# Layer 1 of a four-layer network: one variance for two norms, expert logits from the centred tile, and a denser deal of the convolution's steps

## The chip, the cores and the metric

The kernel runs on all 8 cores of one Trainium2 chip. Each core computes one sequence of the batch, with the same program and no exchange between cores. The metric is the device time of the slowest core in microseconds (us). TensorE, VectorE, ScalarE, GpSimd and SyncE run their own instruction streams and wait for each other on semaphores.

## The reference, cut to what matters

The network has four layers on a tile of 128 channels by 512 tokens. The change lies in layer 1. Its norm, its convolution branch and its mixture of experts compute this:

```
xn  = (x - mean) / sqrt(var + 1e-5)                  # the layer's own norm, per token
# branch 1: the convolution
h   = layer_norm(xn) * sc_w + sc_b                   # a norm of the normed tile
phase = (h @ phz_w + phz_b) * scale;  gate = silu(h @ fc_w + fc_b)
hh  = norm(real part of a decaying, turning running sum over tokens of h)
x1  = hh * gate + xn
x1 += silu(norm(x1) @ fc1 + b) @ fc2 + b
# branch 2: the soft mixture of 8 experts
cw  = softmax(xn @ w_router) * softmax(10 * xn @ w_gating), normalised over experts
y   = sum over e of (silu(xn @ w_gate[e]) * ((cw[e] * xn) @ w_up[e])) @ w_down[e]
x   = x + x1 + y
```

Beside both branches the stage prepares layer 2's weights: three blocks are rounded to a 4-bit floating format, in blocks of 16, and transposed.

## The kernel before, in words

Layer 1 is one stage, `layer1` (from L1394), between two barriers of all engines. Channels lie on the 128 partitions, tokens on the 512 columns, so a mean over channels is a product with a constant matrix on TensorE.

A norm (`Norm`, from L187) takes these steps: the mean product on TensorE, the subtraction on VectorE (L255), the square on ScalarE (L249), the per-token variance product (L231), a copy that adds the small constant (L262), the power -1/2 on GpSimd (L268), a product that spreads the factor over the channels (L239) and the multiplication on VectorE (L278, L280). The main norm works in two halves of 256 tokens. The convolution's first norm, `n1`, works on all 512 tokens and starts from the finished `xn`.

`SoftMixture` (L1217 on) has 32 products of each kind, one for each of 8 experts and 4 blocks of 128 hidden units. Step m is called below by its three parts: gate m (L1274, a matmul into one of two PSUM banks, followed by Silu m on ScalarE, L1333), up m (L1306, followed on VectorE by the product with the Silu, L1387, called hidden m here), and after four of them the down products (L1312). The step loop puts gate m+1 ahead of up m. Before each of the first eight steps stands a small product that spreads one expert's token weights (L1297), which VectorE multiplies with `xn` (L1380). The ring of expert weights has three slots, loaded by SyncE's queue (L1257). The token weights come from 21 small VectorE instructions (L1347 to L1369), four transposes (L1289) and a ScalarE copy (L1326).

`SpectralConv` (L1066 on) does its phase and running sums in chains of VectorE instructions (L1156 to L1199), then `n2`, `n3`, four fc1 products (L1106) with Silu (L1137), four accumulated fc2 products (L1111) and the last sums (L1212, L1213). `PrepareWeights` (L1487 on) is VectorE work too (L1461 to L1480), three blocks in six pieces each.

The order on each engine is fixed when the program is written. Each branch is a generator that yields after a step, and `take_turns` (L69) picks the lane with the smallest position divided by its rate. The rates are 1 for the convolution, 2 for the mixture and 1 for the preparation, which starts 2 positions late. Each engine deals out its own copy of this order; a wait inside a step holds everything behind it on that engine.

Of the kernel before, what the change touches and what calls it, by code (L numbers as in the profile page):

```python
# [186 lines left out]
class Norm:  # L187
# [119 lines left out]
    def gpsimd(self, pool):  # L307
        yield
        self.gpsimd_power(pool)
        yield  # L310
        yield

# [746 lines left out]
class MainNorm(Norm):  # L1059


    def __init__(self, k, s, bank2):
        super().__init__(k, s, "main", k.x[:, :], k.xn[:, :], s.psum("main_bank", [P, T])[:, :], bank2=bank2)


class SpectralConv:  # L1066
# [8 lines left out]
    def __init__(self, k, s, bank):  # L1075
        w, self.k = k.w, k
        sb = lambda n, sh=(P, T): s.sb(f"sc_{n}", list(sh))
        self.bank, self.bank2 = bank, s.psum("sc_bank2", [P, T])[:, :]
# [8 lines left out]
        self.n1 = Norm(k, s, "sc_n1", k.xn[:, :], k.h[:, :], bank, None, w("sc_w"), w("sc_b"))  # L1087
        self.n2 = Norm(k, s, "sc_n2", self.hh[:, :], self.hh[:, :], bank, (self.hh_out, 1), w("in_w"), w("in_b"))
        self.n3 = Norm(k, s, "sc_n3", self.x1[:, :], k.h[:, :], bank, (self.x1_out, 1), w("ffn_w"), w("ffn_b"))

    def tensor(self, pe):
        k, w = self.k, self.k.w
        yield from self.n1.tensor(pe)
        pe.wait_ge(self.n1.ready, self.n1.parts)
        pe.matmul(self.bank, w("phz_w"), k.h[:, :], start=True, stop=True).then_inc(self.ph_in, 1)
        pe.matmul(self.bank2, w("fc_w"), k.h[:, :], start=True, stop=True).then_inc(self.fc_in, 1)
        for _ in range(8):
            yield
        yield from self.n2.tensor(pe)
# [13 lines left out]
        ins.then_inc(self.o_in, 1)  # L1113
        yield

    def scalar(self, act):
        w = self.k.w
        yield from self.n1.scalar(act)
# [23 lines left out]
    def gpsimd(self, pool):  # L1142
        yield from self.n1.gpsimd(pool)
        for _ in range(8):
            yield
        yield from self.n2.gpsimd(pool)
        yield
        yield from self.n3.gpsimd(pool)

    def vector(self, dve):  # L1150
# [3 lines left out]
        yield from self.n1.vector(dve)  # L1154
# [62 lines left out]
class SoftMixture:  # L1217
# [41 lines left out]
    def tensor_logits(self, pe):  # L1259

        for t in range(NT):
            ins = pe.matmul(self.y_ps[:, 2 * EXPERTS * t:2 * EXPERTS * (t + 1)], self.k.xn[:, t * P:(t + 1) * P],
                            self.k.w("choose"), start=True, stop=True)
        ins.then_inc(self.lg_in, 1)

# [11 lines left out]
    def tensor(self, pe):  # L1277
# [6 lines left out]
        self.tensor_gate(pe, 0)  # L1284
        self.tensor_gate(pe, 1)
        yield
# [3 lines left out]
        ins.then_inc(self.turned, 1)  # L1290
        yield
        pe.wait_ge(self.cw_t_out, 1)
        for m in range(EXPERTS * NF + self.LAG):
            if m < EXPERTS:
                if m:
                    pe.wait_ge(self.xs_out, m)
                pe.matmul(self.spread_ps, self.k.fold[:, m:m + 1].broadcast_to([self.ROWS, P]), self.cw_t[:, :],  # L1297
                          start=True, stop=True).then_inc(self.spread_in, 1)
            if m >= 1:
                self.tensor_gate(pe, m + 1)  # L1300
# [20 lines left out]

    def scalar(self, act):

        yield
# [3 lines left out]
        for m in range(EXPERTS * NF + self.LAG):  # L1328
            if m < EXPERTS * NF:
                act.wait_ge(self.g_in, m + 1)  # L1330
                if m >= 2:
                    act.wait_ge(self.hid_out, m - 1)
                act.activation(self.gate[:, m % 2, :], self.g_ps[m % 2][:, :], ACT.Silu).then_inc(self.gate_out, 1)  # L1333
# [7 lines left out]
    def weights(self, dve):  # L1341
# [3 lines left out]
        spread = lambda v: v.unsqueeze(3).broadcast_to([P, 2, NT, EXPERTS])  # L1345
        dve.wait_ge(self.lg_in, 1)
        done(dve.tensor_scalar(lg[:, 0, :, :], self.lg_ps[:, 0, :, :], 1.0, None, ALU.mult))  # L1347
        done(dve.tensor_scalar(lg[:, 1, :, :], self.lg_ps[:, 1, :, :], 10.0, None, ALU.mult))
# [22 lines left out]

    def vector(self, dve):

        k, done = self.k, self.done
        yield
        yield
        for m in range(EXPERTS * NF + self.LAG):
            if m < EXPERTS:
                dve.wait_ge(self.spread_in, m + 1)
                dve.tensor_tensor(self.xs[:, m, :], k.xn[:, :], self.spread_ps, ALU.mult).then_inc(self.xs_out, 1)  # L1380
# [13 lines left out]
def layer1(k):  # L1394

    nc = k.nc
    with Stage(nc) as s:
        sc_bank = s.psum("sc_bank", [P, T])[:, :]
        norm = MainNorm(k, s, sc_bank)
        conv, mix = SpectralConv(k, s, sc_bank), SoftMixture(k, s, norm.banks[0])  # L1400
        prep = PrepareWeights(k, s, norm.banks[0], mix)
        with nc.Block() as block:
# [5 lines left out]
            def _(pe):  # L1408
                k.need(pe, "later")
                for _ in norm.tensor(pe):  # L1410
                    pass
                pe.wait_ge(norm.ready, norm.parts)
                mix.tensor_logits(pe)
                take_turns((conv.tensor(pe), 1, .5), (mix.tensor(pe), 2, .5), (prep.tensor(pe), 1, 2))

            @block.scalar
            def _(act):
                k.need(act, "later")
                for _ in norm.scalar(act):
                    pass  # L1420
                mix.scalar_softmax(act)
                prep.scalar_exponents(act)
                take_turns((conv.scalar(act), 1, .5), (mix.scalar(act), 2, .5), (prep.scalar(act), 1, 2))

            @block.gpsimd
            def _(pool):
                for _ in norm.gpsimd(pool):
                    pass
# [4 lines left out]
            def _(dve):  # L1433
                k.need(dve, "later")
                mix.vector_constants(dve)
                for _ in norm.vector(dve):
                    pass
                for _ in mix.weights(dve):
                    pass
                take_turns((conv.vector(dve), 1, .5), (mix.vector(dve), 2, .5), (prep.vector(dve), 1, 2))  # L1440
# [1166 lines left out]
```

## Time and profile before

| what | value |
|---|---|
| median of 2 runs | 701.64 us (697.67 and 705.62) |
| the profiled execution: time, and span of its slowest core | 695.68 us, 693.9 us |
| spans of the eight cores | 691.4 to 693.9 us |
| TensorE busy over the span | 566.5 us, 82% |
| VectorE busy | 507.2 us, 73% |
| ScalarE busy | 341.0 us, 49% |
| GpSimd busy | 280.8 us, 40% |
| layer 1, first matmul to last VectorE instruction (core 7) | 286.3 to 408.4 us |

Times in the rows are microseconds from the start of the span of core 7, the slowest. A timeline row gives the start, the duration, the engine, the line of the kernel, what is written from what is read, the count of merged instructions, and in brackets the idle time before it with what ended it. An fp32 matmul shows as two records (x2). Ends of matmuls are modelled and overlap the next start, so spacings are read from start to start.

### The profile page before, as it was taken

The page shows a single profiled execution, that of the slowest core. Times are in us where ns is not written, and L with a number is a line of the kernel's source. Part 1 is how long each engine was busy: PE and PEld are TensorE (multiplying, and loading weights), DVE is VectorE, ACT ScalarE, POOL GpSimd, SP SyncE. Part 2 cuts the span into 40 slices and gives each one's busy share as a digit, 9 for nine tenths or more (in the row PEclk, how much of TensorE's full clock was granted, in tenths as well). Part 3 has the DMA queues.
Part 4 walks back from the last instruction along what each step waited for, and adds up shares of the span by engine and source line. Part 5 has one row for each costly group of instructions (what it writes and reads, how often), then busy time and mean ns, then how long its engine had stood idle before and what let it go on. Part 6 is the DMA issues. An engine that isn't in the chain of part 4 may idle for free. (4 is left out here: it accounts for less than half of the span.)

```text
span 693.9 us, 6827 instructions; the slowest of 8 cores (691.4 to 693.9 us)
## 1 busy us (share of the span) xinstructions
PE 566.5 (82%) x1761; PEld 263.2 (38%) x1761; DVE 507.2 (73%) x994; ACT 341.0 (49%) x712; POOL 280.8 (40%) x266
## 2 busy tenths in 40 slices
PE   3977797879889887789999979974898387788776
PEld 2444443424444433444445443333452033233322
DVE  3899886666767884468685625959437879999995
ACT  0437788464467994142322126551235966745530
POOL 0472344326934453000000002410001489998995
PEclk9999887788975999789999988995859579988988
DMA  8940002221131223411211000000300234232220
GB/s 254 354 145 0 1 17 53 53 47 23 39 67 33 39 57 67 134 35 47 91 45 46 0 1 0 0 1 1 121 0 3 63 60 121 69 124 55 61 56 15
DMA packets 43270, 41.64 MB, mean 60 GB/s; under 512 B 35776, under 2 KB 36032, under 8 KB 42592
## 3 DMA queue, kind: packets, MB, share of 16 engines
q1 hardware_dynamic: 43232, 41.21, 21.7%
q8 instruction: 15, 0.25, 0.2%
q14 instruction: 23, 0.19, 0.1%
HBM read 32.48 MB, written 0.33 MB: 47 GB/s over the span
## 5 line engine op out<-in xcount | busy, mean ns | idle before, releaser
L2149 DVE TENSOR_TENSOR_SCAN s_ss_st<-s_ss_da,s_banks 128x512 f32<-128x512 f32 x64 | 74.6, 1208 | 1.1
L541 POOL TENSOR_SCALAR s_exps<-s_exps,s_inv 128x512 bf16<-128x512 bf16 x64 | 45.2, 714 | 60.1 <-DVE s_inv L611 60.0
L853 POOL TENSOR_TENSOR s_loc_work<-s_loc_work,s_loc_tot 128x384 f32<-128x384 f32 x32 | 27.9, 872 | 49.7 <-DVE s_loc_tot L987 49.7
L594 DVE TENSOR_SCALAR_CACHE_REDUCE s_scores<-s_att_s 128x512 bf16<-128x512 f32 x64 | 43.5, 680 | 4.1 <-PE s_att_s L486 3.1
L2286 PE MATMUL s_banks<-s_hid,s_experts 128*128 128x512 f32 x64 | 34.0, 657 | 11.9 <-DVE s_norm_cen L2348 11.9
L517 ACT ACTIVATE s_exps<-s_scores 128x512 bf16<-128x512 bf16 x64 | 39.9, 623 | 7.4 <-DVE s_scores L597 7.3
L2185 POOL TENSOR_TENSOR s_ss_hc<-s_ss_st,s_ss_cs 128x512 f32<-128x512 f32 x32 | 40.7, 1272 | 7.0 <-DVE s_ss_st L2149 6.8
L268 POOL TENSOR_TENSOR s_sc_n_rstd<-s_sc_n_var,held_pack 128x4 f32<-128x4 f32 x3 | 3.0, 1006 | 99.6 <-DVE s_sc_n_var L262 99.6
L527 ACT ACTIVATE s_junk_act<-s_exps 128x512 bf16<-128x512 bf16 x64 | 39.7, 620 | 0.1
L1387 DVE TENSOR_TENSOR s_hid<-s_gate,s_u_ps 128x512 f32<-128x512 f32 x32 | 22.0, 686 | 24.0 <-PE s_u_ps L1306 21.0
L2190 POOL TENSOR_TENSOR s_ss_hc<-s_ss_st,s_ss_cs 128x512 f32<-128x512 f32 x31 | 39.4, 1271 | 0.0
L1999 PE MATMUL s_banks<-s_ss_hc,held_pack 128*128 128x512 f32 x64 | 35.4, 637 | 2.2 <-POOL s_ss_hc L2190 1.5
L2278 PE MATMUL s_banks<-xn,s_experts 128*128 128x512 f32 x64 | 34.4, 673 | 1.9 <-ACT s_hid L2315 1.9
L2315 ACT ACTIVATE s_hid<-s_banks,held_pack 128x512 f32<-128x512 f32 x32 | 21.9, 688 | 28.4 <-PE s_banks L2278 28.4
L1333 ACT ACTIVATE s_gate<-s_g_ps 128x512 f32<-128x512 f32 x32 | 18.4, 595 | 35.5 <-PE s_g_ps L1274 32.0
L1274 PE MATMUL s_g_ps<-xn,s_experts 128*128 128x512 f32 x64 | 35.0, 633 | 0.0
L1306 PE MATMUL s_u_ps<-s_weighted_x,s_experts 128*128 128x512 f32 x64 | 33.3, 602 | 0.8 <-DVE s_weighted_x L1380 0.8
L843 POOL TENSOR_TENSOR s_loc_rn<-s_loc_ss,held_pack 128x8 f32<-128x8 f32 x16 | 27.7, 1729 | 12.7 <-DVE s_loc_ss L938 12.7
L486 PE MATMUL s_att_s<-s_att_k,s_att_q 64*128 64x512 bf16 x64 | 25.9, 419 | 7.0 <-DVE s_scores L594 4.5
L509 ACT ACTIVATE s_rot<-s_att_s 128x512 bf16<-128x512 f32 x32 | 17.4, 596 | 28.6 <-PE s_att_s L447 27.0
L773 PE MATMUL s_loc_bank<-s_loc_k,s_loc_q 64*128 64x192 f32 x128 | 25.2, 438 | 7.5 <-DVE s_loc_work L979 6.6
L897 ACT ACTIVATE s_loc_work<-s_loc_work,s_loc_nm 128x192 f32<-128x192 f32 x64 | 28.4, 449 | 2.5 <-DVE s_loc_nm L983 2.3
(456 smaller groups left out, 1383.8 us busy)
## 6 DMA issues: line engine op xcount, KB each, us to landing
s_ss_cs<-held_c SPq DMA_DIRECT2D x32, 256.0 KB, 4.2
s_experts<-in_moe SPq DMA_DIRECT2D x8, 768.0 KB, 4.4
held_pack<-in_pack SPq DMA_DIRECT2D x1, 4947.5 KB, 41.2
s_experts<-in_moe SPq DMA_DIRECT2D x8, 512.0 KB, 6.0
held_pack_early<-in_pack_early SPq DMA_DIRECT2D x1, 3050.0 KB, 27.0
held_pack_early<-in_pack_early SPq DMA_DIRECT2D x1, 1357.0 KB, 9.2
held_packb<-in_packb SPq DMA_DIRECT2D x1, 1320.2 KB, 14.3
held_pack_early<-in_pack_early SPq DMA_DIRECT2D x1, 1024.0 KB, 17.2
```

The lines of the kernel that those rows point to most:

```text
L517: act.activation(self.ex[:, u % self.EXPS, :], self.sc[:, u % self.SCORES, :], ACT.Exp).then_inc(self.e_ready, 1)
L527: act.activation(self.junk_act[:, :], self.ex[:, u % self.EXPS, :], ACT.Copy, accum_out=self.stat(self.tot, u)).then_inc(self.summed_act, 1)
L541: pool.tensor_scalar(row, row, self.stat(self.inv, u), 1.0, ALU.mult, ALU.mult).then_inc(self.scaled, 1)
L594: dve.tensor_scalar(row, self.s_ps[u % 2][:, :], 1.0, MASKED, ALU.mult, ALU.max, accum_out=top).then_inc(self.s_copied, 1)
L1274: pe.matmul(self.g_ps[m % 2][:, :], self.ring[:, e % self.SLOTS, n * P:(n + 1) * P], self.k.xn[:, :], start=True, stop=True).then_inc(self ...
L1306: pe.matmul(self.u_ps[m % 2][:, :], self.ring[:, e % S, DFF + n * P:DFF + (n + 1) * P], self.xs[:, e, :], start=True, stop=True).then_inc( ...
L1999: pe.matmul(y, w("ident"), self.hc[:, j % self.HCS, 1, :], start=False, stop=(n == N_STATE - 1)).then_inc(self.ysum, 1)
L2149: dve.tensor_tensor_scan(self.st[:, r, c, way], self.da[:, u % self.DEEP, c, way], self.dbu[:, c, way], 0.0, ALU.mult, ALU.add).then_inc(s ...
L2185: pool.tensor_tensor(self.hc[:, h, 0, :], self.st[:, r, 0, :], row, ALU.mult).then_inc(self.hc0_out, 1)
L2190: pool.tensor_tensor(self.hc[:, h, 1, :], self.st[:, r, 1, :], row, ALU.mult).then_inc(self.hc1_out, 1)
L2278: pe.matmul(self.h_ps[m % 2], self.ring[:, e % S, n * P:(n + 1) * P], k.xn[:, :], start=True, stop=True).then_inc(self.h_in, 1)
L2286: ins = pe.matmul(self.y_ps, self.ring[:, e % S, DFF + c * P:DFF + (c + 1) * P], self.hid[:, e % self.PAIR, c, :], start=(c == 0), stop=(c ...
```

## The change

A new class, `NormPair`, takes the place of the main norm and of `n1`. It computes mean, centred tile and variance once. From the variance v it makes two factors: (v + eps)^-1/2 for `xn`, and (v(1 + eps) + eps^2)^-1/2, which takes the centred tile straight to the convolution's normed tile. The first is computed in two halves and spread into the banks of the mean; the second in one piece and spread later into the convolution's second bank. The expert logits are a product of the centred tile, and VectorE multiplies them by the per-token factor. The mixture's order moves: gates 0, 1 and 2 come before the turns begin, gate m+2 stands ahead of up m instead of gate m+1, and Silu m+1 stands in ScalarE's step m. The convolution loses its three yields for `n1`, and its rate goes from 1 to 1.25 on TensorE, ScalarE and VectorE.

```diff
+class NormPair:
+    def tensor_var(self, pe):
+        for p, bank in enumerate(self.banks):
+            pe.matmul(bank[:, self.cut(p)], self.k.w("mean"), self.k.x[:, self.cut(p)], ...).then_inc(self.mean_ready, 1)
+        ...                                     # per-token variance as in Norm
+    def gpsimd_power(self, pool):
+        for p in range(2):                      # first = "outer", 2 columns each
+            pool.wait_ge(self.copied[first], p + 1)
+            pool.tensor_tensor(self.rstd[first][:, cols], self.var[first][:, cols], ..., ALU.pow)
+        pool.wait_ge(self.copied[second], 2)    # second = "inner", 4 columns
+        pool.tensor_tensor(self.rstd[second][:, :], self.var[second][:, :], ..., ALU.pow)
+    def vector_var(self, dve):
+        ...
+            for n in self.order:
+                times, plus = (1.0 + self.EPS, self.EPS * self.EPS) if n == "inner" else (1.0, self.EPS)
+                dve.tensor_scalar(self.var[n][:, cols], bank[:, cols], times, plus, ALU.mult, ALU.add)
+    def vector_hidden(self, dve, banks, gain, bias):
+        for p, bank in enumerate(banks):
+            dve.tensor_tensor(h, self.cen[:, self.cut(p)], bank[:, self.cut(p)], ALU.mult)
+            dve.tensor_scalar(h, h, gain, bias, ALU.mult, ALU.add)
 class SpectralConv:
     def tensor(self, pe):
-        yield from self.n1.tensor(pe)
-        pe.wait_ge(self.n1.ready, self.n1.parts)
+        pe.wait_ge(self.pair.h_ready, 2)
 class SoftMixture:
     def tensor(self, pe):
-        self.tensor_gate(pe, 0)
-        self.tensor_gate(pe, 1)
-        yield
         pe.wait_ge(self.parts_out, 1)
         (four transposes)
-        yield
         pe.wait_ge(self.cw_t_out, 1)
+        self.tensor_spread(pe, 0)
+        yield
         for m in range(EXPERTS * NF + self.LAG):
-            if m < EXPERTS: ...                 # spread product m
+            if 1 <= m < EXPERTS: ...            # spread product m
             if m >= 1:
-                self.tensor_gate(pe, m + 1)
+                self.tensor_gate(pe, m + 2)
     def scalar(self, act):
-        yield
+        self.scalar_gate(act, 0)
         act.wait_ge(self.turned, 1)
         act.activation(self.cw_t[:, :], ..., ACT.Copy)
         yield
         for m in range(EXPERTS * NF + self.LAG):
-            (Silu m)
+            self.scalar_gate(act, m + 1)
     def weights(self, dve, pair):
-        done(dve.tensor_scalar(lg[:, 0, :, :], self.lg_ps[:, 0, :, :], 1.0, None, ALU.mult))
-        done(dve.tensor_scalar(lg[:, 1, :, :], self.lg_ps[:, 1, :, :], 10.0, None, ALU.mult))
+        dve.wait_ge(pair.powered["outer"], 2)
+        done(dve.tensor_tensor(lg[:, 0, :, :], self.lg_ps[:, 0, :, :], per_token, ALU.mult))
+        done(dve.scalar_tensor_tensor(lg[:, 1, :, :], self.lg_ps[:, 1, :, :], 10.0, per_token, ALU.mult, ALU.mult))
     def vector(self, dve):
-        yield
+        self.weigh(dve, 0)
         yield
 def layer1(k):
             def _(pe):
-                (main norm), mix.tensor_logits(pe)
-                take_turns((conv.tensor(pe), 1, .5), (mix.tensor(pe), 2, .5), (prep.tensor(pe), 1, 2))
+                pair.tensor_var(pe)
+                mix.tensor_logits(pe, pair.cen)
+                pair.tensor_first(pe)
+                pe.wait_ge(pair.ready, 2)
+                mix.tensor_gate(pe, 0)
+                mix.tensor_gate(pe, 1)
+                pair.tensor_second(pe)
+                mix.tensor_gate(pe, 2)
+                take_turns((conv.tensor(pe), 1.25, .5), (mix.tensor(pe), 2, .5), (prep.tensor(pe), 1, 2))
             def _(dve):
+                pair.vector_var(dve)
+                weights = mix.weights(dve, pair)
+                next(weights)                   # up to the shifted logits
+                pair.vector_normed(dve, pair.banks)
+                (the rest of the weights)
+                pair.vector_hidden(dve, pair.late, k.w("sc_w"), k.w("sc_b"))
+                take_turns((conv.vector(dve), 1.25, .5), (mix.vector(dve), 2, .5), (prep.vector(dve), 1, 2))
```

## Rows read from the trace of the kernel before

**Rows 1.** Windows: stretch, its length, busy us and count by engine, clock, DMA

```profile
318.00:340.00 22.00, 22.00 (x53) 9.69 (x52) 16.98 (x38) 5.55 (x11) 0.00 (x0) 1.00 0.23 73
```

**Rows 2.** Timeline of TensorE, the gates, the token weights and up 0

```profile
294.40 3.32 PE L1274 MATMUL s_g_ps<-xn,s_experts 128*128 128x512 f32 x4
297.56 1.02 PE L224 MATMUL s_sc_bank<-xn,held_pack 128*128 128x512 f32 x2
299.53 0.64 PE L1289 MATMUL s_y_ps<-held_pack,s_cw_parts 128*96 128x128 f32 x4 [0.95 <-DVE s_cw_parts L1369]
301.27 0.39 PE L1297 MATMUL s_main_bank<-s_cw_t,fold 96*128 96x512 bf16 x1 [1.10 <-ACT s_cw_t L1326]
302.44 1.12 PE L1306 MATMUL s_u_ps<-s_weighted_x,s_experts 128*128 128x512 f32 x2 [0.78 <-DVE s_weighted_x L1380]
```

**Rows 3.** Timeline of ScalarE, the copy that TensorE waits for

```profile
300.64 0.57 ACT L1326 ACTIVATE s_cw_t<-s_y_ps 96x512 bf16<-96x512 f32 x1
```

**Rows 4.** Timeline of TensorE in the mixture's steps

```profile
318.59 3.60 PE L1312 MATMUL s_y_ps<-s_hid,s_experts 128*128 128x512 f32 x8
322.02 0.38 PE L1297 MATMUL s_main_bank<-s_cw_t,fold 96*128 96x512 bf16 x1
322.24 1.02 PE L1274 MATMUL s_g_ps<-xn,s_experts 128*128 128x512 f32 x2
...
333.62 1.02 PE L1306 MATMUL s_u_ps<-s_weighted_x,s_experts 128*128 128x512 f32 x2
334.48 1.02 PE L1274 MATMUL s_g_ps<-xn,s_experts 128*128 128x512 f32 x2
```

**Rows 5.** Timelines of VectorE (two rows) and ScalarE: from up to hidden to Silu

```profile
326.53 0.68 DVE L1387 TENSOR_TENSOR s_hid<-s_gate,s_u_ps 128x512 f32<-128x512 f32 x1
334.74 0.69 DVE L1387 TENSOR_TENSOR s_hid<-s_gate,s_u_ps 128x512 f32<-128x512 f32 x1 [2.05 <-PE s_u_ps L1306]
327.30 0.60 ACT L1333 ACTIVATE s_gate<-s_g_ps 128x512 f32<-128x512 f32 x1 [1.04 <-DVE s_hid L1387]
```

**Rows 6.** Timeline of VectorE: first instruction of five pieces, and what follows each

```profile
308.62 0.55 DVE L1461 TENSOR_REDUCE s_pw_sc<-s_pw_a 128x24 f32<-128x384 f32 x1
...
309.75 0.69 DVE L1380 TENSOR_TENSOR s_weighted_x<-xn,s_main_bank 128x512 f32<-128x512 f32 x1
...
316.00 0.81 DVE L1156 TENSOR_SCALAR s_sc_p<-s_sc_bank,held_pack 128x512 f32<-128x512 f32 x1 [0.17 <-PE s_sc_bank L1095]
...
318.42 0.69 DVE L1380 TENSOR_TENSOR s_weighted_x<-xn,s_main_bank 128x512 f32<-128x512 f32 x1
...
324.77 0.21 DVE L1164 TENSOR_SCALAR s_sc_start<-s_sc_start 128x1 f32<-128x1 f32 x2
...
325.93 0.68 DVE L1380 TENSOR_TENSOR s_weighted_x<-xn,s_main_bank 128x512 f32<-128x512 f32 x1
...
329.30 0.42 DVE L1176 TENSOR_SCALAR s_sc_turns<-s_sc_phi 128x512 f32<-128x512 f32 x1
...
330.94 0.69 DVE L1387 TENSOR_TENSOR s_hid<-s_gate,s_u_ps 128x512 f32<-128x512 f32 x1
...
349.52 0.15 DVE L1187 TENSOR_TENSOR s_sc_start<-held_pack,s_sc_start 128x1 f32<-128x1 f32 x1
...
353.37 0.69 DVE L1387 TENSOR_TENSOR s_hid<-s_gate,s_u_ps 128x512 f32<-128x512 f32 x1
```

**Rows 7.** VectorE's groups by line in the mixture, mean ns second to last

```profile
L1477 DVE SCALAR_TENSOR_TENSOR s_pw_c<-s_pw_a,s_pw_c 128x384 f32<-128x384 f32 (+1 forms) x6 | 3.3, 545 | 0.1
```

**Rows 8.** Timelines of TensorE and VectorE at the stage's end

```profile
394.53 3.60 PE L1312 MATMUL s_y_ps<-s_hid,s_experts 128*128 128x512 f32 x8
...
403.14 3.70 PE L1111 MATMUL s_sc_bank<-s_sc_hid,held_pack 128*128 128x512 f32 x8 [0.78 <-ACT s_sc_hid L1137]
407.75 0.69 DVE L1213 TENSOR_TENSOR x<-x,s_sc_x 128x512 f32<-128x512 f32 x1
```

**Rows 9.** Windows, columns as in rows 1, where the clock is low

```profile
304.00:306.00 2.00, 2.00 (x7) 1.39 (x7) 1.20 (x3) 0.54 (x2) 1.01 (x1) 0.50 0.00 0
```

More of the change, by code:

```diff
@@ L1117, in scalar @@
         w = self.k.w
-        yield from self.n1.scalar(act)
         act.wait_ge(self.fc_in, 1)
@@ L1290, in tensor @@
         ins.then_inc(self.turned, 1)
+        pe.wait_ge(self.cw_t_out, 1)
+        self.tensor_spread(pe, 0)
         yield
-        pe.wait_ge(self.cw_t_out, 1)
         for m in range(EXPERTS * NF + self.LAG):
[L1294 to L1298, printed above, removed]
+            if 1 <= m < EXPERTS:
+                pe.wait_ge(self.xs_out, m)
+                self.tensor_spread(pe, m)
             if m >= 1:
-                self.tensor_gate(pe, m + 1)
+                self.tensor_gate(pe, m + 2)
             if m < EXPERTS * NF:
@@ L1320, in scalar_softmax, with scalar_gate @@
         act.activation(self.lg[:, :, :, :], self.lg[:, :, :, :], ACT.Exp).then_inc(self.ex_out, 1)
+    def scalar_gate(self, act, m):
+        if m < EXPERTS * NF:
+            act.wait_ge(self.g_in, m + 1)
+            if m >= 2:
+                act.wait_ge(self.hid_out, m - 1)
+            act.activation(self.gate[:, m % 2, :], self.g_ps[m % 2][:, :], ACT.Silu).then_inc(self.gate_out, 1)
     def scalar(self, act):
-        yield
+        self.scalar_gate(act, 0)
         act.wait_ge(self.turned, 1)
@@ L1339, in vector_constants, with weights @@
         dve.tensor_copy(self.k.fold[:, :], self.k.w("fold")[0:self.ROWS, :]).then_inc(self.fold_ready, 1)
-    def weights(self, dve):
+    def weights(self, dve, pair):
         done = Chain(dve, self.dve_done)
@@ L1397, in layer1 @@
     with Stage(nc) as s:
[L1398 to L1401, printed above, removed]
+        main_bank, sc_bank, sc_bank2 = (s.psum(n, [P, T])[:, :] for n in ("main_bank", "sc_bank", "sc_bank2"))
+        buffers = tuple(s.sb(f"main_{n}", [P, T])[:, :] for n in ("cen", "sq"))
+        pair = NormPair(k, s, [main_bank, sc_bank], [sc_bank2, sc_bank2], buffers, k.h[:, :], False)
+        conv, mix = SpectralConv(k, s, sc_bank, sc_bank2, pair), SoftMixture(k, s, main_bank)
+        prep = PrepareWeights(k, s, main_bank, mix)
         with nc.Block() as block:
@@ L1418, in _ @@
                 k.need(act, "later")
-                for _ in norm.scalar(act):
-                    pass
+                pair.scalar_square(act)
                 mix.scalar_softmax(act)
                 prep.scalar_exponents(act)
-                take_turns((conv.scalar(act), 1, .5), (mix.scalar(act), 2, .5), (prep.scalar(act), 1, 2))
+                take_turns((conv.scalar(act), 1.25, .5), (mix.scalar(act), 2, .5), (prep.scalar(act), 1, 2))
             @block.gpsimd
             def _(pool):
-                for _ in norm.gpsimd(pool):
-                    pass
+                pair.gpsimd_power(pool)
                 for _ in conv.gpsimd(pool):
@@ L1435, in _ @@
                 mix.vector_constants(dve)
-                for _ in norm.vector(dve):
-                    pass
-                for _ in mix.weights(dve):
-                    pass
-                take_turns((conv.vector(dve), 1, .5), (mix.vector(dve), 2, .5), (prep.vector(dve), 1, 2))
+                pair.vector_var(dve)
+                weights = mix.weights(dve, pair)
+                next(weights)
+                pair.vector_normed(dve, pair.banks)
+                for _ in weights:
+                    pass
+                dve.wait_ge(pair.spread["inner"], 2)
+                pair.vector_hidden(dve, pair.late, k.w("sc_w"), k.w("sc_b"))
+                take_turns((conv.vector(dve), 1.25, .5), (mix.vector(dve), 2, .5), (prep.vector(dve), 1, 2))
 def magnitude_and_sign(act, a, sign, x, ready, before):
```

105 lines of the change are left out of this document (82 added, 23 removed).

## The prediction, made before the changed kernel was seen

> **What bounds the kernel now.** I read the page's 40 slices first, to see which engine is full in which part, then windows over layer 1, then the timelines of each engine there. In the mixture's steps TensorE is busy the whole stretch at the full clock, VectorE 77% of it [rows 1]. The reader is to see that a product starts as soon as the one before has been fed: gate and up start 0.86 us apart, eight down records take 3.43, a spread product 0.22 [rows 4]. TensorE's queue sets the time there, and VectorE's pieces of up to 3.85 us hide behind it [rows 6]. At both ends of the stage it is otherwise. At the start TensorE waits for token weights (0.95), for ScalarE's copy (1.10) and for VectorE (0.78) before up 0 starts at 302.44 [rows 2]. At the end the last down products are fed until 398.0, and then fc1, fc2 and the last sums take until 408.44, 10.3 us after the last down's modelled end at 398.13, with no mixture work beside them [rows 8].
>
> **The start.** The second norm's mean no longer follows the gates; in its place stands the inner spread, eight 128-column records, which I price at 1.0 us, double the four transposes' feed of about 0.5. What stands ahead of it barely moves: logits go first, the outer spread after them, and VectorE's two multiplications and two of its weight instructions change places. So the gates start near 294.4 as before, and take 3.3 at the slow clock [rows 2]. Then: inner spread from 297.5, gate 2 from 298.5, transposes from 299.4 (the token weights, done before 299.5 already now, are some 1.6 earlier and no longer waited for), ScalarE's copy from 300.1 to 300.7 [rows 3], the first expert's spread (0.39), the phase and gate products of the convolution (1.72, two pairs as in rows 4). Up 0 starts at 302.8, against 302.44 [rows 2]. GpSimd's third power and VectorE's two more copies lie beside the logits and cost nothing; if TensorE reached the inner spread first they would cost one power, some 1 us. SyncE's queue issues the same loads in the same order; expert 3's slot still comes free at the first down products, long before its gate, now one step earlier. The table load for Silu moves ahead of ScalarE's copy, into its idle time.
>
> **TensorE's work behind that point.** 32 ups and 29 gates at 0.86 make 52.5; 8 downs at 3.43 make 27.4; 7 spreads 1.5; three matrix steps each of n2 and n3, each taken as 0.86, 5.1; fc1 3.4 and fc2, which now comes before the last down, 3.4 [rows 4, 8]; two sets of transposes 0.7. With the last one's drain of 0.2 that is 94.2. Today the same count without fc1 and fc2, but with the rest of n1, the phase and gate products and gate 2, gives 91.5 where the trace shows 95.7 (302.44 to 398.13), so 4.2 is waits and slow clock today.
>
> **The waits that come in.** This is where I expect the change to lose. Gate j may start when Silu j-2 is done, and that Silu waits for hidden j-4, whose buffer it overwrites; this holds before and after. From the start of an up to its hidden is 1.12 us (333.62 to 334.74), hidden to Silu 0.77 (326.53 to 327.30), a Silu takes 0.60, with 0.05 to TensorE: 2.54 in all [rows 4, 5]. Between up j-4 and gate j stand today four products, so the gate comes 4.30 after that up and VectorE may be 1.76 late. In the new order there are two, 2.58, and VectorE may be 0.04 late. Every piece of convolution or preparation that stands between two hiddens, and that no down products cover, now reaches TensorE. I dealt the turns out with the new rates and followed the four queues with the durations of the rows:
> - Gate 3 waits for Silu 1, which stands behind the copy and the convolution's Silu: 0.65.
> - Spread 2 needs VectorE's second weighted tile, behind phase and scan (2.42), hidden 0 and the small angles (1.2) [rows 6]: 1.15.
> - Spread 4: hidden 2, then turns (1.6) and a preparation piece (1.1) stand ahead of the third tile: 2.4.
> - Gate 11 waits for hidden 7, behind a 1.55 preparation piece (half of it hidden): 0.8.
> - Gate 13 waits for hidden 9, behind 1.55 of preparation and 3.85 of running sum; one set of downs covers most: 1.35.
> - Gate 15 waits for hidden 11, behind the second sum (about 3.5) and two compares (1.1) [rows 6, 7]: 1.55.
> - Gate 22, behind ScalarE's square for n3: 0.6.
> - The last downs: fc2 stands ahead of ups 30 and 31, and VectorE waits for it with hidden 30 behind. After fc2 come the last sums (1.5), hidden 30, 1.5 of preparation, hidden 31: TensorE waits 2.95.
>
> Together 11.45. Each is a difference of two chains of rows, good to perhaps 0.5, and they are not independent.
>
> **The new tail.** Once the downs have ended: the sum into x (0.8), four compares and multiplications of the last preparation block (2.2, from the mean of 0.545 in rows 7), three transposes and three copies (1.3, estimated from the four transposes and the copy in rows 2, 3). That is 4.3, against 10.3.
>
> **The sum.** 302.8 + 94.2 + 11.45 + 4.3 = 412.75 against 408.44: 4.3 us longer. By parts: the start costs 0.4, fc1 and fc2 put 6.9 into the middle and the new waits 11.45, while 4.2 of products leave it (ahead of up 0, or with n1), 4.2 of old waits go, and the tail gives back 6.0. The profiled execution took 695.68, which makes 700.0. The two other runs were 697.67 and 705.62, 2.0 and 9.9 above it; I add 1 for the lower one and forecast 701, which stands against 697 of such runs rather than against the median of 701.64.
>
> **Rivals.** (A) The waits stay hidden and the stage gets shorter. If the step loop loses only the 4.2 it loses today, the sum is 302.8 + 94.2 + 4.2 + 4.3 = 405.5, 2.9 shorter; with no wait at all 7.1 shorter, the most that the change can bring (1%). For it: TensorE shows no gap in rows 1 with the same VectorE pieces; against it: that rests on the 1.76 of slack, which the order gives away. 694 to 698, chance 0.28. The Trainium skill, page Perfetto Trace Analysis, section Optimization Strategy, says that regimes bound by different engines may gain from being interleaved, which is what laying fc1 and fc2 among the experts does; by that rule alone the result would be this rival.
>
> (B) The new gaps drop TensorE's clock. In the trace the clock falls to one half in 304 to 306 [rows 9], after the three waits of rows 2; it is at one half when the gates take 3.32 for what takes 1.72 later [rows 2, 4]. The gap before spread 4 (2.4) and the sparse stretch before it could bring one more such spell, and the end another. A spell as long as the gates' 3.3 [rows 2], or three times that, costs half its length where TensorE sets the pace, so 1.7 to 5 each: 702 to 709, chance 0.22. It decides once a spell falls in a stretch without waits. More than 2% slower, 14 us, would take some 20 us of slow clock beyond the sum, or that with misses in all waits: 0.04 of it. The Trainium skill, page TensorE: Matmul & The Clock Gate, Part 1, states that the gate has two levels and that recent activity sets it; rows 9 agree (0.50).
>
> (C) The order does not do what it says: the second power or the hidden tile is late, and the convolution's products hold TensorE ahead of up 0. VectorE needs two halves of 0.4 and 0.3 each from 298.7, so 300.3, against a first use at 301.1: 0.8 of slack. If it is missed by 1 to 2, everything behind moves: 702 to 704, chance 0.06.
>
> The forecast itself (699 to 703) has 0.44.
>
> **Range and chances.** The lower end takes in most of A, the upper most of B: 692.5 to 708. 2% of the time, 14 us, is about what a measurement of this kernel can tell from no change, and more than the change can bring: faster 0.02, within 0.94, slower 0.04.
>
> **What would show it.** Right: up 0 near 302.8; gates with idle time ended by ScalarE's Silu, itself waiting for hidden, some 4 us in three or four places; spreads 2 and 4 waiting for the weighted tile; a VectorE wait of about 6 us for fc2; a gap of 3 us before the last downs; 4.3 from them to the stage's end. Wrong: TensorE without gaps between 303 and 400 (then A), a clock of 0.5 in a window between 310 and 400 (then B), or an idle TensorE ahead of the phase product (then C). The other layers' times should not move.

## The result and the profile after

The changed kernel takes 701.76 us (median of 43 runs) against 697.36 for the kernel before (median of 42 runs beside it). Every ratio leaves out the disturbed runs, in which some cores had a lower clock than the others, and of experiment 5's profile only its undisturbed cores 4 to 7 are read. The ratio to before is 1.0073, with a 95% interval of 1.0064 to 1.0083: the change makes the kernel some 5.1 us slower. Of the two runs of before that stood ahead of the prediction (median 701.64), one (697.67) lies at what 42 runs put the kernel at, 697.4, and the other (705.62) well above it.

The page of the changed kernel, whose profiled execution took 702.97 us on its slowest core (core 3), shows as much work as before, in a longer span:

```profile
span 701.2 us, 6808 instructions; the slowest of 8 cores (694.7 to 701.2 us)
...
PE 566.8 (81%) x1751; PEld 261.7 (37%) x1751; DVE 507.4 (72%) x996; ACT 340.8 (49%) x711; POOL 281.1 (40%) x266
```

Below, a layer's time on a core is counted from its first mean product to that of the next layer (the last one's to the end of the span). Layer 1 took 123.1 us before on seven of the eight cores, 130.1 after on six and 129.7 on the other two: 7.0 us more. Layer 2 took 86.9 in both on most cores, layer 3 197.5 to 198.4 before on seven cores and 197.2 to 198.2 after on seven.

The timeline of TensorE in layer 1 of the changed kernel, with every product up to the last downs that it waited for, answers [rows 2, 4] (L1372 is the gate, L1400 the up, L1406 the down, L1361 the spread of an expert's weights):

```profile
300.92 0.39 PE L1361 MATMUL s_main_bank<-s_cw_t,fold 96*128 96x512 bf16 x1 [0.68 <-ACT s_cw_t L1428]
...
302.87 1.02 PE L1400 MATMUL s_u_ps<-s_weighted_x,s_experts 128*128 128x512 f32 x2
...
304.30 1.12 PE L1372 MATMUL s_g_ps<-xn,s_experts 128*128 128x512 f32 x2 [0.19 <-ACT s_gate L1422]
...
307.13 0.39 PE L1361 MATMUL s_main_bank<-s_cw_t,fold 96*128 96x512 bf16 x1 [0.85 <-DVE s_weighted_x L1475]
...
313.41 0.39 PE L1361 MATMUL s_main_bank<-s_cw_t,fold 96*128 96x512 bf16 x1 [2.23 <-DVE s_weighted_x L1475]
...
314.50 1.68 PE L1400 MATMUL s_u_ps<-s_weighted_x,s_experts 128*128 128x512 f32 x2
...
316.39 1.90 PE L1372 MATMUL s_g_ps<-xn,s_experts 128*128 128x512 f32 x2
...
328.76 1.13 PE L1372 MATMUL s_g_ps<-xn,s_experts 128*128 128x512 f32 x2 [0.59 <-ACT s_gate L1422]
...
336.91 1.12 PE L1372 MATMUL s_g_ps<-xn,s_experts 128*128 128x512 f32 x2 [1.02 <-ACT s_gate L1422]
...
342.79 1.12 PE L1372 MATMUL s_g_ps<-xn,s_experts 128*128 128x512 f32 x2 [1.32 <-ACT s_gate L1422]
...
365.12 1.13 PE L1372 MATMUL s_g_ps<-xn,s_experts 128*128 128x512 f32 x2 [0.21 <-ACT s_gate L1422]
...
406.23 5.40 PE L1406 MATMUL s_y_ps<-s_hid,s_experts 128*128 128x512 f32 x8 [2.67 <-DVE s_hid L1491]
```

Two things are to be seen. The gaps stand where the prediction put them, and each is a little shorter than it said. And two stretches run at the slow clock, each behind a wait (of 2.23 and 2.67) and with no wait inside: the gate at 316.39 takes 1.90 where the others take 1.02, and the last downs take 5.40 where [rows 4] have 3.60. The windows say the same (the column after the five engines is the granted clock):

```profile
312.00:314.00 2.00, 0.59 (x2) 0.40 (x3) 1.90 (x6) 0.00 (x0) 0.00 (x0) 1.00 0.00 0
...
316.00:318.00 2.00, 2.00 (x4) 0.97 (x3) 1.72 (x4) 0.60 (x1) 0.00 (x0) 0.50 0.00 0
...
404.00:406.00 2.00, 0.00 (x0) 0.00 (x0) 1.90 (x5) 0.00 (x0) 0.00 (x0) 1.00 0.00 0
...
408.00:410.00 2.00, 2.00 (x3) 0.66 (x2) 0.00 (x0) 0.00 (x0) 0.00 (x0) 0.50 0.00 0
```

What VectorE did ahead of the last downs, in its own timeline: it stood 6.12 us for fc2, and hiddens 30 and 31 (L1491) came behind the last sums and a preparation piece.

```profile
401.88 0.75 DVE L1305 SCALAR_TENSOR_TENSOR s_sc_x<-s_sc_bank,held_pack,s_sc_x 128x512 f32<-128x512 f32 x1 [6.12 <-PE s_sc_bank L1207]
402.66 0.69 DVE L1306 TENSOR_TENSOR x<-x,s_sc_x 128x512 f32<-128x512 f32 x1
403.39 0.69 DVE L1491 TENSOR_TENSOR s_hid<-s_gate,s_u_ps 128x512 f32<-128x512 f32 x1
403.99 0.34 DVE L1579 TENSOR_SCALAR s_pw_c<-s_pw_a 128x352 f32<-128x352 f32 x1
404.36 1.08 DVE L1581 SCALAR_TENSOR_TENSOR s_pw_c<-s_pw_a,s_pw_c 128x352 f32<-128x352 f32 x2
405.48 0.69 DVE L1491 TENSOR_TENSOR s_hid<-s_gate,s_u_ps 128x512 f32<-128x512 f32 x1
```

### The profile page after: what moved, and what is told of

Read it like the earlier page. It is cut to its first block and busy times, and to the rows that moved or that the text cites. A ratio compares the mean times of both kernels' runs of the same rounds, so it can differ in the third digit from the quotient of the medians.

```text
span 701.2 us, 6808 instructions; the slowest of 8 cores (694.7 to 701.2 us)
## 1 busy us (share of the span) xinstructions
PE 566.8 (81%) x1751; PEld 261.7 (37%) x1751; DVE 507.4 (72%) x996; ACT 340.8 (49%) x711; POOL 281.1 (40%) x266
## 5 line engine op out<-in xcount | busy, mean ns | idle before, releaser
L1372 PE MATMUL s_g_ps<-xn,s_experts 128*128 128x512 f32 x64 | 35.7, 645 | 3.8 <-ACT s_gate L1422 3.3
L1491 DVE TENSOR_TENSOR s_hid<-s_gate,s_u_ps 128x512 f32<-128x512 f32 x32 | 21.8, 686 | 22.6 <-PE s_u_ps L1400 22.4
L1400 PE MATMUL s_u_ps<-s_weighted_x,s_experts 128*128 128x512 f32 x64 | 33.2, 603 | 0.0
L1406 PE MATMUL s_y_ps<-s_hid,s_experts 128*128 128x512 f32 x64 | 30.6, 623 | 2.7 <-DVE s_hid L1491 2.7
L948 POOL TENSOR_TENSOR s_loc_rn<-s_loc_ss,held_pack 128x8 f32<-128x8 f32 x16 | 27.7, 1729 | 11.8 <-DVE s_loc_ss L1043 11.8
L268 POOL TENSOR_TENSOR s_main_rstd<-s_main_var,held_pack 128x2 f32<-128x2 f32 x4 | 2.8, 696 | 71.5 <-DVE s_main_var L262 71.5
```

Of the source, the lines that this page charges most:

```text
L1372: pe.matmul(self.g_ps[m % 2][:, :], self.ring[:, e % self.SLOTS, n * P:(n + 1) * P], self.k.xn[:, :], start=True, stop=True).then_inc(self ...
L1400: pe.matmul(self.u_ps[m % 2][:, :], self.ring[:, e % S, DFF + n * P:DFF + (n + 1) * P], self.xs[:, e, :], start=True, stop=True).then_inc( ...
```

## The experiments

The theories: (G) putting gate m+2 ahead of up m gives VectorE's slack away; (F) the convolution's rate of 1.25 puts fc2 in front of the last hiddens; (P) the pair of norms itself saves. The rival to G and F is (D), that VectorE has simply too much dealt into the mixture.

**1. One gate ahead.** The changed kernel with

```diff
-                self.tensor_gate(pe, m + 2)
+                self.tensor_gate(pe, m + 1)
...
-                mix.tensor_gate(pe, 2)          # ahead of the turns
```

> The changed kernel with one thing undone: gate m+1 (not m+2) ahead of up m, and no gate 2 before the turns. Theory G (the order of the gates gives away VectorE's slack): the gaps ended by a Silu that itself waits for a hidden (0.59, 1.02, 1.32 and 0.21 us in the changed kernel's trace) go, so 3 us less than the changed kernel; the gap of 2.7 ahead of the last downs stays, so still 1 to 2 us more than before (ratio 1.002 to 1.004). Rival D (VectorE has too much dealt into the mixture at the rate of 1.25, whatever the gates' order): the gaps move from the gates to the ups and the time stays within 1 us of the changed kernel (ratio 1.006 to 1.008). Rival W (the third gate ahead of the turns was worth something): slower than the changed kernel by the one product.

Measured: ratio to before 1.0037 (1.0011 to 1.0064); layer 1 took 126.4 us on most cores, 3.7 less than in the changed kernel. All gaps ended by a Silu are gone. On core 4, the slowest (its layer took 126.8), three waits inside the mixture are left after the first eight steps. Ahead of them stands the wait of 2.23 for the weighted tile, as in the changed kernel, but the up behind it takes 1.02 where it took 1.68:

```profile
316.48 0.39 PE L1361 MATMUL s_main_bank<-s_cw_t,fold 96*128 96x512 bf16 x1 [2.23 <-DVE s_weighted_x L1475]
...
317.57 1.02 PE L1400 MATMUL s_u_ps<-s_weighted_x,s_experts 128*128 128x512 f32 x2
...
337.69 1.10 PE L1400 MATMUL s_u_ps<-s_weighted_x,s_experts 128*128 128x512 f32 x2 [0.42 <-DVE s_hid L1491]
...
341.57 1.12 PE L224 MATMUL s_sc_bank<-s_sc_hh,held_pack 128*128 128x512 f32 x2 [1.07 <-DVE s_sc_hh L1292]
...
405.90 5.40 PE L1406 MATMUL s_y_ps<-s_hid,s_experts 128*128 128x512 f32 x8 [2.07 <-DVE s_hid L1491]
```

Four gaps of 3.14 us together became two of 1.49, so D is right only for the running sums. G holds, but not for all of the 3.7: the slow stretch behind spread 4 is gone too, on every core, and it was worth 1.7 (see Rival B below). The rest is 2.0 at the gates (1.65 of waits, and the drain of a product at each of two), 0.6 at the last downs, whose wait fell from 2.67 to 2.07, and 0.5 lost in the first steps, where spread 2 waits 1.31 instead of 0.85.

**2. A third buffer for the Silu.** The changed kernel's order, and

```diff
-  s.sb("gate", [P, 2, T])  ...  self.gate[:, m % 2, :]
+  s.sb("gate", [P, 3, T])  ...  self.gate[:, m % 3, :]
-            if m >= 2:
-                act.wait_ge(self.hid_out, m - 1)
+            if m >= 3:
+                act.wait_ge(self.hid_out, m - 2)
```

> The changed kernel with its order untouched, but a third buffer for the Silu's result, so that Silu m waits for hidden m-3 instead of m-2. Theory G says that this wait and no other carries VectorE's lateness to the gates: the same four gaps go or shrink to what the ups then wait for (up m still needs hidden m-2, 1.5 us later in the queue): 2 to 3 us less than the changed kernel, ratio to before 1.003 to 1.004. Rival D: no change against the changed kernel, since the ups stop at the same hidden.

Measured: ratio 1.0032 (1.0010 to 1.0054), layer 1 126.6 us on seven cores: 3.5 less, nearly as much as the other order gave. The gaps at 11, 13 and 15 shrank to an up's 0.43 and the n2 mean's 1.06; gate 22's 0.21 is left, which is ScalarE's square. So the wait that carried VectorE's lateness to the gates is the one that frees the Silu's buffer, shown from two sides. In time it was worth 1.5 here: the last downs start 117.9 us into the layer instead of 119.4. The other 2.0 are slow clock that did not fall at the layer's end. The last downs on this run's slowest core:

```profile
403.17 3.70 PE L1406 MATMUL s_y_ps<-s_hid,s_experts 128*128 128x512 f32 x8 [2.67 <-DVE s_hid L1491]
```

The same gap of 2.67 stands in front, yet they run at the full clock (3.70 against 5.40), which gives 1.7, and the three transposes after them give 0.3. The gap alone does not decide the clock.

**3. fc2 behind the last ups.** The changed kernel with one more empty turn ahead of fc2 and of the last sums:

```diff
+        yield
         pe.wait_ge(self.hid_out, NF)            # fc2 follows
...
-        for n in range(NF):
+        for n in range(NF + 1):
             yield
         dve.wait_ge(self.o_in, 1)
```

> The changed kernel with one more empty turn ahead of fc2 on TensorE and ahead of the last sums on VectorE: fc2 then stands behind ups 30 and 31 and before the last downs. Theory F (VectorE stands waiting for fc2 with hiddens 30 and 31 behind it): the gap of 2.67 us before the last downs goes, 2.7 less than the changed kernel; if the slow clock in the last downs (5.40 where the others take 3.60) came from that gap, 1.8 more, 4.5 in all: ratio to before 1.001 to 1.003. Rival: the gap moves to the convolution's last sums, which then end after the mixture's: no gain.

Measured: ratio 0.9996 (0.9978 to 1.0013); layer 1 took 125.3 us or 125.4 on five cores (4.8 less than changed) and 123.7 to 123.9 on three. The layer gained what was expected, the whole a little more. TensorE and VectorE of core 4:

```profile
310.91 0.39 PE L1362 MATMUL s_main_bank<-s_cw_t,fold 96*128 96x512 bf16 x1 [2.23 <-DVE s_weighted_x L1476]
...
312.00 1.68 PE L1401 MATMUL s_u_ps<-s_weighted_x,s_experts 128*128 128x512 f32 x2
...
395.75 1.88 PE L1401 MATMUL s_u_ps<-s_weighted_x,s_experts 128*128 128x512 f32 x4
397.46 3.60 PE L1208 MATMUL s_sc_bank<-s_sc_hid,held_pack 128*128 128x512 f32 x8
400.90 3.60 PE L1407 MATMUL s_y_ps<-s_hid,s_experts 128*128 128x512 f32 x8
```

```profile
398.90 0.69 DVE L1492 TENSOR_TENSOR s_hid<-s_gate,s_u_ps 128x512 f32<-128x512 f32 x1
401.10 0.75 DVE L1306 SCALAR_TENSOR_TENSOR s_sc_x<-s_sc_bank,held_pack,s_sc_x 128x512 f32<-128x512 f32 x1 [1.51 <-PE s_sc_bank L1208]
```

No gap is left, and the last sums are done beside the last downs. F holds: one place in VectorE's order was worth 2.7 us of waiting, and 1.8 of slow clock in the last downs went with it. The 1.5 to 1.7 that the three shorter cores have more is the slow stretch behind spread 4. On core 2, one of them, the same wait stands in front and the up runs at the full clock:

```profile
310.50 0.39 PE L1362 MATMUL s_main_bank<-s_cw_t,fold 96*128 96x512 bf16 x1 [2.23 <-DVE s_weighted_x L1476]
...
311.58 1.02 PE L1401 MATMUL s_u_ps<-s_weighted_x,s_experts 128*128 128x512 f32 x2
```

**4. The pair alone.** The new norms and logits, with the old order, old rates and three empty turns in the place of the old norm's (shown for TensorE; ScalarE's and VectorE's lanes get the same, and gates, Silus and spreads stand as before):

```diff
-                take_turns((conv.tensor(pe), 1.25, .5), ...)
+                take_turns((conv.tensor(pe), 1, .5), ...)
+        for _ in range(3):
+            yield
         pe.wait_ge(self.pair.h_ready, 2)
```

> The kernel before with the two norms replaced by the pair and the logits from the centred tile, but with the old deal: rates 1, 2, 1, three empty turns where the old first norm stood, gates 0 and 1 first and gate m+1 ahead of up m. Theory P (the pair itself saves, the deal loses): TensorE drops one mean product (0.86) and one set of variance products (0.8), up 0 comes about 0.9 earlier, so 1.5 to 2.5 us less than before, ratio 0.9965 to 0.998. Rival: the pair's chain (third power, four half-width VectorE instructions ahead of the turns) costs what it saves, ratio 1.000 within 0.001, or costs more, above 1.

Measured: ratio 0.9899 (0.9877 to 0.9922), 7 us faster than before. Both my theory's size and the rival miss: the gain is some three times what I expected. Layer 1 takes 118.3 to 118.5 us on six cores (119.9 on two), 4.8 less than before. On core 7, whose layer starts at 284.41:

```profile
292.11 3.54 PE L1378 MATMUL s_g_ps<-xn,s_experts 128*128 128x512 f32 x4 [0.51 <-DVE xn L414]
295.48 1.05 PE L349 MATMUL s_sc_bank<-held_pack,s_pair_rstd_inner 128*128 128x128 f32 x8
296.37 0.60 PE L1391 MATMUL s_y_ps<-held_pack,s_cw_parts 128*96 128x128 f32 x4
...
298.88 1.12 PE L1407 MATMUL s_u_ps<-s_weighted_x,s_experts 128*128 128x512 f32 x2 [0.83 <-DVE s_weighted_x L1482]
...
387.93 3.60 PE L1413 MATMUL s_y_ps<-s_hid,s_experts 128*128 128x512 f32 x8
```

Up 0 starts 14.47 us into the layer (before: 302.44 - 286.27 = 16.17), since the token weights are done earlier and the transposes wait for nothing; that is 1.7. The last downs end at 107.12 (before 111.86), which adds 3.0: the variance products and the spread of `n1` (1.7) are gone from between, and so is the slow stretch of [rows 9], in which gate 2 and up 1 lost 1.2. The tail of 11.2 is unchanged. I had priced two products and 0.9 at the start, and forgot the waits and the slow stretch that the norm stood in. The other 2 us of the gain lie in the later layers (below).

**5. Both edits.** One gate ahead, and fc2 behind the last ups.

> The changed kernel with both edits of the first two theories: gate m+1 ahead of up m, and fc2 behind the last ups. If the two losses are separate, their gains add: the stage takes 130.1 - 3.8 - 4.8 = 121.5 us from its first matmul to the next stage's, and the ratio to before is 0.997 to 0.999. Rival (one hides the other): not below 124 us, ratio 1.000 or more. It should stay above the pair with the old deal (118.4), since the two waits for the weighted tile (1.3 and 2.2) are left.

Measured: ratio 1.0001 (0.9977 to 1.0025), where 0.997 to 0.999 was expected; layer 1 122.3 to 122.4 us on cores 4 to 7, 7.8 less than the changed kernel. The two gains add (3.7 and 4.8 make 8.5) but for 0.7, and 0.6 of that was counted in both: the last downs' wait, which experiment 1 cut from 2.67 to 2.07 and experiment 3 removed. Of the 7.8 some 3.5 is slow clock (1.7 behind spread 4, 1.8 in the last downs).

**6. Rate 1.** The first experiment's kernel with the convolution's rate at 1 on the three engines (`, 1.25, .5)` becomes `, 1, .5)`).

> The changed kernel with gate m+1 ahead of up m and the convolution's rate back at 1, fc2 where that rate puts it, behind the mixture. Theory F says that the rate of 1.25 costs what it does because it puts fc2 in front of the last hiddens: without the gap of 2.1 to 2.7 and the slow last downs, but with part of the old tail (two fc1 products, fc2, last sums, some 8 us), 119 to 121 us of stage, ratio 0.993 to 0.996. Rival E (the early convolution steps, which come three turns sooner than before, are the loss): the waits for the weighted tile stay at 3.5 us together and the stage is above 121.

Measured: ratio 0.9935 (0.9896 to 0.9973), layer 1 118.55 us on seven cores. The rate alone is worth 7.8 us (126.4 to 118.55), 4.0 of which experiment 5 had by moving fc2 only (126.4 to 122.4); 3.8 is the density beyond that. The three missing turns cost nothing: the waits for the weighted tile are 0.29, 0.26 and 0.73, and the layer is as short as with the pair alone. So E falls, and it is the density, not the early start. The end of the mixture, of TensorE's timeline:

```profile
390.56 3.70 PE L1406 MATMUL s_y_ps<-s_hid,s_experts 128*128 128x512 f32 x8 [1.16 <-DVE s_hid L1491]
394.10 1.88 PE L1202 MATMUL s_sc_bank<-h,held_pack 128*128 128x512 f32 x4
396.75 3.70 PE L1207 MATMUL s_sc_bank<-s_sc_hid,held_pack 128*128 128x512 f32 x8 [0.78 <-ACT s_sc_hid L1232]
```

**7. Faster preparation.** The kernel with both edits, with `(prep, 1.25, 3)` for `(prep, 1, 2)`.

> As the run with both edits, and the preparation at a rate of 1.25 that starts 3 positions late instead of 1 and 2, so that its last pieces come before the last downs. If the tail of preparation behind the last downs (2.2 us of VectorE, 0.5 of transposes, 0.6 of copies) is on the path, the stage is 3 us shorter than in the run with both edits, 118.5, ratio 0.993 to 0.995. Rival: VectorE is too full, and its later pieces make TensorE wait for hiddens: no gain or a loss.

Measured: ratio 0.9934 (0.9900 to 0.9967), layer 1 120.9 to 121.0 us on six cores, 1.4 less where I had expected 3. The n2 mean's wait grew from 1.07 to 2.19, and behind it the preparation's first transposes, now early, hold TensorE 0.66 on core 0. On the other seven cores the clock falls at once behind the mean's wait: from the mean to the next up (335.19 to 339.03 on core 1) it takes 3.84 us, where the full clock with that wait of 0.66 makes 2.98, so 0.9 of the missing gain is slow clock. The ratio looks better than that, because the later layers took 4.7 us less than before's on four of the cores.

**8. The pair with a dense end.** The fourth experiment's kernel with a convolution rate of 1.4, fc2 behind up 31, and preparation as above.

> The pair with the old order of gates and three empty turns at the head of the convolution, then a rate of 1.4 so that fc2 still falls behind up 31 and before the last downs, and the preparation at 1.25 from 3. If dense dealing pays once no wait stands in it, TensorE's work sets the time: 113 to 116 us of stage against 118.4 with the old deal, ratio 0.983 to 0.987. Rival (dense steps of VectorE between hiddens stop TensorE even with one gate ahead): 118 us or more, ratio 0.990 or above.

Measured: ratio 0.9959 (0.9938 to 0.9980), layer 1 122.9 us, 4.5 more than with the old deal. There are seven waits inside the mixture of 7.4 us together, the n2 mean's 2.21 the longest, and behind up 0 no slow stretch on any core. The rival is right.

**9 and 10. Two more scans at the end of layer 1**, in the kernel before and in the pair alone, to see whether the later layers' time depends on when they start:

```diff
+                for _ in range(2):
+                    spare(dve.tensor_tensor_scan(conv.phi[:, :], k.w("one").broadcast_to([P, T]), conv.p[:, :], 0.0,
+                                                 ALU.mult, ALU.add))
```

> The kernel before with two more scans of 1.22 us at the very end of layer 1, on VectorE, with everybody waiting: 2.45 us of work that computes nothing. It asks whether the later layers' time depends on when they start (layer 3 took 194.9 to 198.4 us on different cores with the same instructions, by where its slow clock fell). Theory S (shifts): layer 1 125.6 us, but the total is not 2.45 more; anything from 0 to 5, with layer 3 off by over 1 us on most cores. Rival (nothing but the stage): ratio 1.0035.

> The pair with the old deal and the same two scans. Its gain was 6.9 us, of which 4.8 lies in layer 1 and the rest in layer 3 (195 us on six cores, against 197.5 before). If the rest is a matter of where the slow clock falls, it may be lost or kept with the shift: theory S says that it changes (ratio anywhere from 0.991 to 0.998); the rival, that the pair brings it in some other way, says 0.9934, 2.45 above the pair alone.

Measured: ratio 1.0031 (1.0009 to 1.0052) with before, and 0.9947 (0.9928 to 0.9967) with the pair. With before, layer 3 did go from 197.5 to 195.0 on five cores, but on the same cores layer 1 took 127.7 to 127.9 instead of the 125.6 of the other three, so that layers 1 to 3 together are 410.8 us on core 0 and 410.9 on core 1. The slow stretches change places, and here the sum nearly stays (core 3 has 409.4), as the rival said. With the pair, layer 3 stayed at 195.1 on six cores. Why the pair's later layers are some 2 us shorter than before's (282.3 to 282.6 us on five cores against 284.4 on core 4 before) is not settled by this; it did not go away with a shift of 2.45 us. Core 6 of before's own profile has 282.3 as well, beside a layer 1 of 125.2, so the pair is not needed for it.

**11. Rate 1.1.** The first experiment's kernel with a convolution rate of 1.1.

> The changed kernel with gate m+1 ahead of up m and a convolution rate of 1.1: all four fc1 products fall before the last downs, fc2 behind them, so no hidden waits behind it. If rate 1.25 lost through fc2 in front of the last hiddens and through TensorE's waits for VectorE, and rate 1 leaves idle time in its tail, this should be the better of both: 116.5 to 118 us of layer 1, ratio 0.990 to 0.993. Rival (the waits for the weighted tile and the running sums grow with the rate): 119 us or more.

Measured: ratio 1.0031 (1.0011 to 1.0051), layer 1 125.4 us on six cores, 7 us more than at the rate of 1, a clear miss. VectorE and TensorE at its end, on core 1:

```profile
400.24 1.09 DVE L1584 SCALAR_TENSOR_TENSOR s_pw_c<-s_pw_a,s_pw_c 128x352 f32<-128x352 f32 x2
407.26 0.75 DVE L1305 SCALAR_TENSOR_TENSOR s_sc_x<-s_sc_bank,held_pack,s_sc_x 128x512 f32<-128x512 f32 x1 [5.93 <-PE s_sc_bank L1207]
...
409.49 1.08 DVE L1587 SCALAR_TENSOR_TENSOR s_pw_c<-s_pw_a,s_pw_c 128x352 f32<-128x352 f32 x2
```

```profile
411.75 0.90 PE L1641 MATMUL s_main_bank<-held_pack,s_pw_raw 128*128 128x128 f32 x3 [4.61 <-DVE s_pw_raw L1590]
```

VectorE again stands for fc2, 5.93 us, and now the sum of the mixture and the last preparation pieces wait behind it; at the rate of 1 they come ahead of it and fill that time. Inside the mixture two ups wait 0.79 and 2.22 for hiddens behind the running sums, and a slow stretch stands behind the second (eight downs take 5.29 on core 1).

**12. The pair at a rate of 1.2**, three empty turns kept.

> The pair with the old gates and the three empty turns, convolution rate 1.2: three fc1 products before the last downs, the fourth and fc2 behind. 117 to 118 us of layer 1 against 118.4, ratio 0.988 to 0.992, if dense dealing pays while fc2 stays behind the mixture. Rival: 119 us or more, by waits of TensorE for the running sums between hiddens.

Measured: ratio 0.9943 (0.9910 to 0.9976), layer 1 121.0 us on six cores, 2.6 more than at the rate of 1. Its final preparation transposes wait 2.77 behind fc2's sums. The rival is right. Of all that was run, the pair alone with the old deal has the lowest ratio. It beats both kernels; from experiments 6, 7 and 12 the intervals do not part it, and in layer 1 only experiment 6 is level with it (118.55 against 118.4).

## Why the prediction was right or wrong

**Two steps failed: the base that 701 was set beside, and the slow clock, which the sum put at nothing.** The working said 4.3 us longer than the profiled execution of 695.68, added 1 and named 701. That number lies 0.6 below the 701.64 given as the time before, so beside it the forecast reads as a little faster, while its working says slower. The prediction did say that 701 stands against 697, and there it was right: before takes 697.36, and 701 over that is 1.005 where 1.0073 was measured. But the time before stayed 701.64; with two runs 8 us apart, the lower one (697.67) was the better base, and the forecast should have been set beside it. The second step is in the mechanism. The sum went by waits alone and left new slow stretches to rival B; they fell in layer 1 for 3.5 us, and the layer grew by 7.0 us where 4.3 stood in the sum.

**The time of 701 was partly luck.** It lies within 0.8 of 701.76. But the sum was 2.7 short of what layer 1 grew by, and the timed whole grew by 1.9 less than the layer (5.1 against 7.0). Why the whole grew less is open; the profiled execution of before lies below its median (695.68, 697.36) and that of the changed kernel above (702.97, 701.76).

**Up 0.** Forecast 302.8 on before's clock, 16.5 us into the layer; measured 302.87 - 286.83 = 16.0.

**The waits.** Forecast and measured idle, in order: gate 3 0.65 and 0.19; spread 2 1.15 and 0.85; spread 4 2.4 and 2.23; gate 11 0.8 and 0.59; gate 13 1.35 and 1.02; gate 15 1.55 and 1.32; gate 22 0.6 and 0.21; last downs 2.95 and 2.67. All eight are there, and inside the mixture no other is. The idle times sum to 9.1; counted from start to start, as the forecast did, each is about 0.16 longer (the modelled drain of a product), which makes 10.4 against 11.45. Their cause is shown by experiments 1 and 2 for the gates and by 3 for the last downs. For spreads 2 and 4 it is read from the trace and from the spreads' waits at the rate of 1 (1.3 together, against 3.5 in experiment 1, which differs from it by the rate alone).

**The tail.** Forecast 4.3; measured from the last downs' end (411.63) to the last copy's (416.25) 4.6, with its three transposes at the slow clock.

**Rival B came true as well.** It was given as another case, but it adds to the sum. Two slow stretches fell in layer 1 on seven of the eight cores: from 314.50 to 318.98, 4.48 us for products that take 2.80 at the full clock, and the last downs, 1.8. That is 3.5 together, within the 1.7 to 5 each that it was priced at. The Trainium skill, page TensorE: Matmul & The Clock Gate, Part 1, says that recent activity sets the level; the windows agree in that each low stretch follows one in which TensorE did little (0.59 of 2 us at 312, 0.00 of 2 at 404), and experiments 2 and 3 show such gaps (2.67, and 2.23 on three cores) that the clock did not fall after. Why it falls after one and not after the other is open; in experiment 3 the three cores are those whose up 0 started 0.2 to 0.4 us later.

**Layer 1 as a whole.** Forecast 4.3 more, B apart; measured 7.0 more in the profiled layer and 5.1 in the timed whole. From the forecast: 0.5 less at up 0, 1.0 less in waits, 3.5 of slow clock, 0.3 at the tail make 6.6; 0.4 is left unassigned.

**Rivals A and C.** A, the waits stay hidden, fell: TensorE stood still ten times between the copy and the stage's end. C, the hidden tile late, fell: the phase product started at 301.15 without a wait. The tile was done at 300.6, so the slack was 0.5 and not 0.8. In experiments 1, 5, 6, 7 and 11, where gate 2 no longer stood ahead, the product did wait 0.23 for it, so the slack was there only because of that gate.

**What the prediction did not price apart** is the pair itself. Its sum held the gain, as work that leaves the middle and old waits that go, and charged it against the deal. Experiment 4 shows 4.8 us of it in layer 1, and the new deal then takes 11.8 back (118.35 to 130.1): 7.8 by the rate (126.4 to 118.55) and 3.7 by the gates, near the whole. Counted the other way, 3.5 of the 11.8 is the slow clock of Rival B, and the rest waits and order.

## What to carry to other kernels

A prefetch is worth what stands between it and the buffer that it needs freed: moving a product one place earlier in an in-order queue also moves its wait ahead of everything behind it, and here that cut VectorE's slack from 1.76 to 0.04 us by the rows. Three gates waited 2.9 us together for it, and the old order or a third buffer left 1.5 of such waits. When steps are dealt out to interleave two branches, look for the one wait with the other branch's work behind it on the same engine (fc2 and the last sums here, 6 us of VectorE). Its place was worth 4.8 us here and the density beyond it 3.8, and an empty turn was enough to move it. A change of several edits should be priced edit by edit: here the pair was worth -7 us and the deal more than that in the other direction. A layer's time includes the slow clock that happened to fall in it, so a gain is read wait by wait before it is put down to the edit. And a forecast should name its direction against the same runs that its number comes from.

## What the runs showed of the hardware

The slow clock costs whichever stretch it falls in, and it can fall in different stretches on the cores of one execution with the same instructions: layer 3 took 192.3 us on core 0 and 198.2 on core 1 of the changed kernel's profile. The length of the wait in front does not decide it. After 2.23 us in experiment 3 it fell on five cores and not on three; after 2.21 in experiment 8 on none; after 2.19 in experiment 7 on all, on core 0 some 2 us later than on the others. What it takes in one layer is sometimes given back in another (layer 1 of before with two scans took 127.8 on core 0 and 125.6 on core 1, and layers 1 to 3 together 410.8 and 410.9), but not always: in the changed kernel's profile the sums are 408.8 on core 0 and 414.8 on core 1. So an experiment on one layer is read from that layer's time on most cores, with its slow stretches named, and the total of one core says little of an edit worth a few us.
